# One span's convolution moved to TensorE, ScalarE's tables loaded by hand, a new order of the steps

### What is the reference?

```
xz = einsum('btd,ed->bte', x, W_in);  x_in, z = halves of xz      # 256 channels each
xc = depthwise causal convolution of x_in with conv_w (4 taps) + conv_b
u  = silu(xc)
dt_lo, B, C = parts of u @ W_xproj.T
dt = softplus(dt_lo @ W_dt.T + b_dt)
for each of 16 states: h = h * exp(dt * A) + dt * B * u;  y += h * C     # a scan over time
y  = (y + u * D_skip) * silu(z);  out = y @ W_out.T
```

### What does the change do?

Four things change.

1. For span 1, `m_conv`'s eight VectorE instructions become one step `m_taps` on TensorE: eight products of x_in, shifted by the tap, with a 128x128 diagonal of that tap's weights, summed in a flow bank. The diagonals are made once by a new POOL step `set_t`, one instruction over 128x1024. `m_u` reads the flow bank, in two halves with conv_b as its bias. Span 0 keeps the convolution on VectorE.
2. ScalarE's tables are loaded by hand, one of three: a gate table (Silu, Tanh), a scan table that holds Exp and Ln, a root table. There are 17 loads instead of 20.
3. Every number in `PLAN` is new; the banks' numbering follows TensorE's order.
4. In the flow banks `m_taps` takes its turn, so later pairs take other banks.

```
+def taps_on_tensor(span):
+    return span in (1,)
 def mamba_steps(span):
     m = norm_steps(span) + [Step("m_in", span=span)]
-    m += [Step("m_conv", span=span, t=t) for t in range(TAPS)]
+    m += [Step("m_taps", span=span)] if taps_on_tensor(span) else \
+        [Step("m_conv", span=span, t=t) for t in range(TAPS)]
+TABLE_OF = {"uh": GATE_TABLE, "rt_a": GATE_TABLE, "m_u": GATE_TABLE, "m_z": GATE_TABLE,
+            "m_sp": SCAN_TABLE, "m_exp": SCAN_TABLE, "m_dt": SCAN_TABLE,
+            "a_mag": ROOT_TABLE}
-    flow = [s for s in order["pe"] if s.kind in ("uh", "ug")]
+    flow = [s for s in order["pe"] if s.kind in ("uh", "ug", "m_taps")]
+                elif k == "m_taps":
+                    pe.wait_ge(misc_free, s.in_copied)
+                    pe.wait_ge(taps_ready, 1)
...
+                    if s.bank_from:
+                        bank_wait(pe, s.bank_from)
+                    at = SPAN_STARTS[s.span]
+                    for h in range(HALVES):
+                        for j in range(TAPS):
+                            ins = nc.tensor.matmul(flow_ps[s.bank][:, h * W:(h + 1) * W], tap_diag[:, h, j, :],
+                                                   x_in[:, h, at + j:at + j + W],
+                                                   start=j == 0, stop=j == TAPS - 1)
+                        ins.then_inc(tap_done, 1)
+                if k in TABLE_OF:
+                    table(TABLE_OF[k])
+                    if taps_on_tensor(s.span):
+                        act.wait_ge(tap_done, taps_before(s.span + 1))
+                        for h in range(HALVES):
+                            ins = nc.scalar.activation(u[:, s.span, h, :], two(flow_ps[s.bank])[:, h, :],
+                                                       ACT.Silu, bias=conv_b[:, h, :])
+                elif k == "set_t":
...
+                    tt(tap_diag[:, :, :, :], ident.unsqueeze(1).unsqueeze(1).to_broadcast(every),
+                       conv_w.unsqueeze(3).to_broadcast(every), ALU.mult).then_inc(taps_ready, 1)
-    "late_warm": (689, 690, 691, 692, 693, 698, 699),
+        "late_warm": (0, 676, 682, 687, 690, 836, 976),
```

More of the change, by code:

```diff
@@ L194, in side_steps @@
         steps = mamba_steps(span)
+        prelude = [i for i, s in enumerate(steps) if s.kind == "m_exp"][0]
         side[f"mamba{span}"], side[f"states{span}"] = steps[:prelude], steps[prelude:]
@@ L197, in side_steps @@
     side["split"] = [Step("w_split", t=j) for j in range(len(CHUNKS))]
-    side["setup"] = [Step("set_v"), Step("set_w"), Step("set_b")]
+    side["setup"] = [Step("set_t"), Step("set_v"), Step("set_w"), Step("set_b")]
     side["warm"] = [Step("warm", t=j) for j in range(WARM_STEPS)]
@@ L251, in engines_of, with taps_before @@
     return PARTS_OF[k]
+def taps_on_tensor(span):
+    return span in (1,)
+def taps_before(span):
+    return sum(HALVES * (1 if taps_on_tensor(i) else TAPS) for i in range(span))
 def drives_on_pool(span):
@@ L288, in program_steps @@
         steps.extend(chain)
-    steps.sort(key=lambda s: min(s.at.values()))
+    steps.sort(key=lambda s: s.at.get("pe", min(s.at.values())))
     number(steps)
@@ L304, in flow_banks @@
 def flow_banks(order):
-    flow = [s for s in order["pe"] if s.kind in ("uh", "ug")]
+    flow = [s for s in order["pe"] if s.kind in ("uh", "ug", "m_taps")]
     gate_bank, begun = {}, set()
     for q, s in enumerate(flow):
-        s.leads = s.b not in begun
-        begun.add(s.b)
+        if s.kind != "m_taps":
+            s.leads = s.b not in begun
+            begun.add(s.b)
         s.bank = q % FLOW_BANKS
@@ L314, in flow_banks @@
             gate_bank[s.b] = s.bank
+    taps_bank = {s.span: s.bank for s in flow if s.kind == "m_taps"}
     for s in order["dve"]:
@@ L317, in flow_banks @@
             s.bank = gate_bank[s.b]
+    for s in order["act"]:
+        if s.kind == "m_u":
+            s.bank = taps_bank.get(s.span)
     q = 0
     for s in order["pe"]:
-        q += s.kind in ("uh", "ug")
+        q += s.kind in ("uh", "ug", "m_taps")
         if s.kind == "late":
@@ L353, in number @@
     norms, updates = [], [0] * len(SPAN_STARTS)
+    for s in sorted((s for s in steps if s.kind == "cb"), key=lambda s: min(s.at.values())):
+        s.by_pool = weighs_on_pool(s.b)
+        cbs[s.by_pool] += 1
+        scaled[s.b] = s.by_pool, cbs[s.by_pool]
     for s in steps:
@@ L414, in number @@
             s.set, s.xt_ready = xt_at[s.span, turn_of(s)]
-        if s.kind == "m_conv":
+        if s.kind in ("m_conv", "m_taps"):
             s.in_copied = in_at[s.span]
@@ L586, in c_of, with bank_wait @@
             return bc_sb[:, s.state % BC_RING, 1, :].unsqueeze(1).to_broadcast([P, HALVES, W])
+        def bank_wait(e, f):
+            if f.kind == "m_taps":
+                e.wait_ge(u_ready, f.span + 1)
+            else:
+                e.wait_ge(silu_done if f.kind == "uh" else act_done, f.b + 1)
         class Count:
@@ L699, in _ @@
                     if s.bank_from:
-                        taken = silu_done if s.bank_from.kind == "uh" else act_done
-                        pe.wait_ge(taken, s.bank_from.b + 1)
+                        bank_wait(pe, s.bank_from)
                     for j in range(WARM_PRODUCTS):
@@ L873, in _, with table @@
         def _(act):
+            loaded = [None]
+            def table(name):
+                if loaded[0] != name:
+                    nc.scalar.preload_act_table_set(name)
+                    loaded[0] = name
+            table(GATE_TABLE)
             for s in steps["act"]:
                 k = s.kind
+                if k in TABLE_OF:
+                    table(TABLE_OF[k])
                 if k == "w_split":
@@ L938, in _ @@
                 elif k == "m_u":
-                    act.wait_ge(tap_done, HALVES * TAPS * (s.span + 1))
-                    nc.scalar.activation(u[:, s.span], conv[(TAPS - 1) % 2], ACT.Silu) \
-                        .then_inc(u_ready, 1)
+                    if taps_on_tensor(s.span):
[3 more added lines that the diff above has]
+                                                       ACT.Silu, bias=conv_b[:, h, :])
+                        ins.then_inc(u_ready, 1)
+                    else:
+                        act.wait_ge(tap_done, taps_before(s.span + 1))
+                        nc.scalar.activation(u[:, s.span], conv[(TAPS - 1) % 2], ACT.Silu) \
+                            .then_inc(u_ready, 1)
                 elif k == "m_xp":
```

35 lines of the change are left out of this document (19 added, 16 removed), and 111 rows, old and new, of the table PLAN.

### What does the profiler show before the change?

One profiled execution on the slowest core, in us unless ns is written; L12 is line 12 of the kernel. 1 busy time (PEld: TensorE's weight loads), 2 busy tenths in 40 slices (PEclk: granted clock), 3 DMA queues, 4 the chain that ended last, 5 costly groups with the idle time before them and its releaser, 6 DMA issues.

```text
span 280.9 us, 4654 instructions; the slowest of 8 cores (273.8 to 280.9 us)
## 1 busy us (share of the span) xinstructions
PE 242.8 (86%) x1463; PEld 195.6 (70%) x1463; DVE 179.4 (64%) x474; ACT 159.7 (57%) x324; POOL 138.0 (49%) x124
## 2 busy tenths in 40 slices
PE   8899999916609954989989999999899999999995
PEld 6788887803305422855746999988788898879994
DVE  1476349267998789779996627354497454875331
ACT  3467466996669852686844644461934467434450
POOL 2008564879733695119740264563317606470562
PEclk9979999986985699599999999999999999999999
DMA  3964811272533242123000000000000000000001
GB/s 67 304 141 138 236 47 37 63 265 86 144 85 113 93 122 85 46 75 122 29 1 2 0 2 0 0 2 1 2 0 1 2 0 4 1 0 2 0 4 37
DMA packets 9513, 16.58 MB, mean 59 GB/s; under 512 B 1288, under 2 KB 2832, under 8 KB 9360
## 3 DMA queue, kind: packets, MB, share of 16 engines
q1 hardware_dynamic: 9488, 16.27, 19.4%
HBM read 15.94 MB, written 0.33 MB: 58 GB/s over the span
## 4 chain that ended last, share of the span: by engine, by line
PE 53%; DVE 15%; ACT 12%; issue 10%; POOL 4%; DMA 4%; SPq 1%; DVEq 0%; ACTq 0%; POOLq 0%
PE y L767 14%; PE flow L681 9%; PE flow L682 8%; PE flow L683 8%; DVE decay L1163 6%; PE misc L741 3%; DMA x<-x_dram 3%; PE m_c L816 3%; ACT decay L990 2%; DVE scan L1170 2%; POOL val L1250 2%; ACT xn L883 1%; PE m_c L697 1%; PE misc L798 1%; DMA bc_sb<-bc_dram 1%
## 5 line engine op out<-in xcount | busy, mean ns | idle before, releaser
L1250 POOL TENSOR_TENSOR val<-val,spread_w 128x512 f32<-128x512 f32 x56 | 71.7, 1290 | 78.3 <-ACT spread_w L905 51.0
L681 PE MATMUL flow<-xt_hi,w_hi 128*128 128x256 f32 x240 | 77.1, 321 | 0.7 <-ACT val L913 0.5
L682 PE MATMUL flow<-xt_lo,w_hi 128*128 128x256 f32 x240 | 68.4, 285 | 0.0
L683 PE MATMUL flow<-xt_hi,w_lo 128*128 128x256 f32 x240 | 68.2, 284 | 0.0
L767 PE MATMUL y<-val,w_down 128*128 128x256 f32 x240 | 61.0, 383 | 0.8 <-POOL val L1250 0.6
L1099 DVE TENSOR_TENSOR val<-val,flow 128x512 f32<-128x512 f32 x56 | 38.0, 685 | 31.7 <-PE flow L683 20.6
L681 PEld LDWEIGHTS flow<-xt_hi,w_hi 128*128 128x128 f32 x240 | 46.3, 193 | 5.0 <-DVE xt_lo L1040 1.4
L767 PEld LDWEIGHTS y<-val,w_down 128*128 128x128 f32 x240 | 42.0, 190 | 8.2 <-POOL val L1250 2.2
L913 ACT ACTIVATE val<-flow 128x512 f32<-128x512 f32 x60 | 34.9, 597 | 21.6 <-PE flow L683 14.0
L682 PEld LDWEIGHTS flow<-xt_lo,w_hi 128*128 128x128 f32 x240 | 46.4, 193 | 0.6 <-issue 0.2
L1259 POOL TENSOR_TENSOR scan<-dtu,bc_sb 128x512 f32<-128x512 f32 x32 | 40.0, 1270 | 13.4 <-PE m_c L816 9.7
(11 more groups left out here) (152 smaller groups left out, 306.6 us busy)
## 6 DMA issues: line engine op xcount, KB each, us to landing
bc_sb<-bc_dram SPq DMA_DIRECT2D x32, 256.0 KB, 3.2
stage<-split_dram SPq DMA_DIRECT2D x15, 256.0 KB, 4.6
w_down<-down_dram SPq DMA_DIRECT2D x1, 1152.0 KB, 7.8
w_down<-down_dram SPq DMA_DIRECT2D x1, 768.0 KB, 9.3
sel<-sel_dram SPq DMA_DIRECT2D x1, 288.0 KB, 8.4
stage<-split_dram SPq DMA_DIRECT2D x1, 264.0 KB, 5.6
proj<-proj_dram SPq DMA_DIRECT2D x1, 257.5 KB, 3.8
x<-x_dram SPq DMA_DIRECT2D x2, 128.0 KB, 5.1
```

The lines of the kernel that those rows point to most:

```text
L681: nc.tensor.matmul(out, w[0], xs[0], start=True, stop=False)
L682: nc.tensor.matmul(out, w[0], xs[1], start=False, stop=False)
L683: return nc.tensor.matmul(out, w[1], xs[0], start=False, stop=True)
L1250: tt(v, v, spread_of(s), ALU.mult).then_inc(cb_pool, 1)
```

### What were the times without the change?

| | us |
|---|---|
| median of 3 runs | 279.28 |
| the three runs | 278.89, 279.28, 282.09 |
| span of the profiled execution, slowest core | 280.9 |
| shortest core of it | 273.8 |
| TensorE busy | 242.8 (86%) |
| VectorE, ScalarE, POOL busy | 179.4, 159.7, 138.0 |

### What did the forecast say?

TensorE was taken as busiest overall, but VectorE as setting the stage of span 0's 16 states. Terms -1.5 - 2.8 - 4.0 - 1.0 = -9.3 us took the median 279.3 to 270.0 us, range 265.5 to 275.5.

### What happened to the run time?

The kernel now needs 2.9% less time.

The changed kernel takes 271.75 us (median of 4 runs, 271.46 to 272.42), the kernel before, on the same chip, 279.86. The ratio is 0.971, with a 95% interval of 0.965 to 0.977: 2.9% faster, 8.1 us by the medians. Medians of times are over all executions of a kernel, a few of which ran in a slower state; over the fast ones alone, as the ratios are, they lie up to 0.4 us lower, that of e4 0.8 (277.5), and that of the kernel before beside e1 to e4 0.7 (278.9). The forecast was 270.0 us, in a range of 265.5 to 275.5.

What follows compares the result with a forecast made beforehand.

Steps and rivals of the forecast that it cites:

- the forecast case: Whole kernel: all terms come as summed, 9.3 us won, 270.0 us; chance 0.73.
- a rival that it had priced apart: Span 0's states: down weights queued ahead delay the fourth state's row, 3.7 us lost, 274.0 us; chance 0.09, shared with tables.
- The head, -1.5: Start to first scan, 0 to 59.22 us: earlier u and store, fewer warm steps, win 1.5 us; bounds 0 to 4.45.
- The diagonals, 0: First 50 us: the one POOL instruction set_t is hidden in POOL's idle time, cost 0.
- The convolution, -2.8: Span 0's states: removing span 1's eight convolution instructions from VectorE wins their whole 2.8 us.
- The taps, hidden: Span 0's states: eight TensorE products, 4.4 or 8.3 us, fit in 16.9 us of idle time, cost 0.
- The rival of the low clock: Span 0's states: taps at half speed take 8.3 us, VectorE waits some 5 us, 275.0 us; chance 0.07.
- the one in which call 2 gives the gain back: Call 2 beside span 1's scans: TensorE sets that stage and half the gain is lost, 274.7 us; chance 0.07.
- The tables among the scans, -4.0: Span 0's states: fewer, better placed ScalarE loads remove 4.0 of VectorE's 6.2 us wait for decays; bounds 0 and 6.2.
- Two signs named for a wrong forecast: Span 0's states: VectorE waits over 3 us for POOL; the fourth state's row lands after its scan could start.
- Last scan of span 0 to call 2, -1.0: That 12.04 us chain: shift -1.1, earlier gate -0.6, span 1's z +0.7, together 1.0 us won; bounds -3 and +2.
- The rest, 0: Span 1's scans and TensorE's last 133.77 us: same work, no change; bounds -2 and +2.

Runs made afterwards that it cites:

- e4: The kernel before with ScalarE's tables loaded as in the changed kernel, every step in its old order: 278.35 us.
- e1: The changed kernel with the 1152 KB of down weights issued ahead of the store of B and C: 269.5 us.
- e6: The changed kernel without the tables loaded, every step in its place: 277.1 us.
- e8: The changed kernel with three more warm steps in calls 0 and 1: 272.9 us.
- e5: The kernel before with only span 1's convolution moved to TensorE, its diagonals made by POOL: 278.9 us.
- e2: The changed kernel with span 1's m_u placed later on ScalarE, behind the decays of states 8 and 9: 273.9 us.
- e3: e2 with span 1's convolution back on VectorE, on both sides of state 7's product with C: 279.2 us.
- e7: e1 with every step from call 5 on in the order of the kernel before: 267.5 us.
- e12: e3 with span 1's m_xp and m_dt products on TensorE moved behind the sums of states 6 and 7: 279.4 us.

### Why the prediction came out as it did

The total was 1.75 us too low, and the forecast case is the one that held, mixed with a rival that it had priced apart. Part of that is luck: the head gave more than its term, the states 2.3 to 3.1 us less, and call 2 and the tail moved against each other. Its steps:

- **The head, -1.5:** measured -2.8. The step "the tables alone give almost nothing here; what counts is how much earlier u, and with it the store, comes" failed in its first half: e6 puts 2.0 us on the tables (e4 0.9 in the old order). Of u's 1.7 us they gave 1.2 (0.3 in e4); the only load ahead of u that differs is that at 13 us, which the reading of 52 to 58 us did not take in, and the three warm steps 0.6 (e8), where 1.5 was set by them.
- **The diagonals, 0:** e5 has them in the old order; its u is 0.1 us later than before and its first scan 0.5, which no run separates from nothing.
- **The convolution, -2.8:** right as VectorE's own time in e5 (3.2 us up to the ninth scan), wrong as a term that adds up: 1.0 us of the whole time, if anything, in the old order, 5.3 in the new one (e2 to e3). (By the starts of what follows, 79.51 and 81.70 us, the eight cost 3.0 us in the kernel before, not 2.8.) The step that failed takes a duration from a row and calls it the edit's worth; it depended on POOL's standing still and on ScalarE's loads.
- **The taps, hidden:** yes. Eight products took 3.6 to 4.2 us, 4.4 forecast at the full clock, and most of the stretch of the taps ran at the higher level even on the slowest core. The rival of the low clock did not come, nor did the one in which call 2 gives the gain back, and the clock of the last stage stayed at 1.00.
- **The tables among the scans, -4.0:** too large by itself: within the 16 states the tables gave 1.7 us in e4, and in the new order 1.6 us in the last eight at most. VectorE's wait for decays fell by 3.0 us on the mean of the cores (6.0 to 3.0), but its wait for POOL rose by 2.2 (1.2 to 3.4). In e4, with the weights where they were, it is nearly the same, 6.0 to 2.7 and 1.2 to 3.1: behind the wait for ScalarE stood one for POOL, which the term left out. The sum of this and the convolution was -6.8; the stage gave -4.5 (-3.7 on the mean), and e1 shows where 2.0 us went: to the rows behind the weights. That rival was priced at 3.7 us with a chance of 0.09, shared with another; its mechanism came as it was told (12.3 us from issue to landing, where 5.9 + 7.8 = 13.7 had been taken), and it cost about 2. It should have been in the sum, as the order of the queue showed it plainly. Two signs named for a wrong forecast appeared here: VectorE waited more than 3 us for POOL among the states on five of eight cores, and POOL waited up to 5.3 us for the fourth state's row.
- **Last scan of span 0 to call 2, -1.0:** on average over the cores 11.2 us became 10.3, about the size foretold, but its largest term was not there to be won: the shift of 1.25 us stands on one of eight cores, the slowest; on seven it took 0.15 before too. After, it is short on all:

```profile
102.76 0.15 DVE L1092 SCALAR_TENSOR_TENSOR shift<-moments,rstd 128x2 f32<-128x2 f32 x1
```

- **The rest, 0:** from call 2's begin on 165.2 us became 165.8, so the sum is near; but it hides -1.5 in call 2 and +2.1 in the tail (-1.4 and +1.5 on the mean), where e7 shows the new order to cost 2. The step that failed is "TensorE's 133.77 us the same products: 0": the products are the same but for some on zeros, yet behind the start of call 3's norm every core takes 136.0 us where it took 133.6, and with the old order of the last calls (e7) 134.3. That is the third sign, the last stage that grows; that norm itself began at 134.6 us on the slowest core, not 138.

**The rule on table loads.** In this case's traces a load costs its 1.28 us and two hundredths more (and the rows of e5 above). By the Trainium skill, ScalarE: Activation LUTs, section "What ACT_TABLE_LOAD costs", it would have been near 2.66; no run here shows the other 1.36 us, and the row's price, by which the forecast went, is the measured one.

### What carries over to other kernels?

Before a transfer is moved to another place of a queue, list what is queued behind it and when each of those is needed; 1152 KB ahead of a small row that a scan waits for cost about 2 us, and one line mends it. The worth of an edit is that of its place: five loads fewer were worth 1.3 us in one order of the kernel and six fewer 5.3 in another, and the same convolution 1.0, if anything, and 5.3; measure each edit from both sides. And read a stage on all cores: a stall on the slowest one alone is not in the median.

### What was not expected of the hardware?

A VectorE instruction can stand through a whole run of POOL's: a TENSOR_SCALAR of 0.40 us took 6.76 us, through the last six instructions of a run of POOL without a gap (e12; five of them are shown). That is so on three of e12's cores (6.74 to 6.76 us) and on one of e3's (5.53 us). On the others the turn passed after each instruction of POOL, and the convolution's stood one against one: e3's SCALAR_TENSOR_TENSOR of 0.47 us then took 1.48. What decides between the two, no run shows.

```profile
L1198 DVE SCALAR_TENSOR_TENSOR work<-x_in,vec,work x12: 472/476/1479, 40.9 to 79.7; 128x256 f32<-128x256 f32 x12
```

The scans and the products with C did not grow beside the same instructions of POOL (at most 0.76 and 0.69 us in all traces). They read the decays from a bank of TensorE's (`decay` is one in the kernel), so only one of their two tensors lies in SBUF. A product with both there did grow, VectorE's part of `w_split` in the kernel before: 0.68 to 0.69 us with POOL idle on all cores, up to 1.33 beside it.

```profile
L1017 DVE TENSOR_TENSOR w_lo<-stage,w_hi x7: 682/697/1325, 8.6 to 26.5; 128x512 fp32r<-128x512 f32 x6, 128x528 fp32r<-128x528 f32 x1
```

The Trainium skill, SBUF — State Buffer, section "SBUF: two separate sides", says that a VectorE instruction with two SBUF inputs and a POOL instruction that reads SBUF shut each other out for a whole instruction. The traces agree with it for the scans, the products with C and `w_split`'s product (the TENSOR_SCALAR takes one tensor and two columns of one value a partition from there); but on those four cores the turn did not pass at the end of one instruction, only when POOL had none left to run.
